# A recurrent layer on 128 partitions: half of the candidate's products with the kept part of the state are issued after the reset gate's products with the fresh part

## The diff under test

In each step the candidate's products with the turned kept part are issued in two halves: those of the first chunk of the contraction (k = 0) where they were, and those of the second (k = 1) behind the reset gate's products with the turned fresh part. No instruction is added or dropped.

```diff
                 pe.wait_ge(kept_turned, t + 1)
                 add_state(ps_s[:, 0, :], slice(0, CW), by_batch(keptT), half[:, 0], last=False)
-                add_state(ps_o[:, u, :], slice(CW, 2 * CW), by_batch(keptT), half[:, 1], last=False)
+
+
+                add_state(ps_o[:, u, :], slice(CW, 2 * CW), by_batch(keptT), half[:, 1], range(1), last=False)
                 pe.wait_ge(fresh_turned, t + 1)
                 add_state(ps_s[:, 0, :], slice(0, CW), by_batch(freshT), whh[:, R]).then_inc(reset_gates, 1)
+                add_state(ps_o[:, u, :], slice(CW, 2 * CW), by_batch(keptT), half[:, 1], range(1, KC), last=False)
                 add_state(ps_o[:, u, :], slice(CW, 2 * CW), by_batch(freshT), whh[:, N]).then_inc(cand_gates, 1)
                 pe.wait_ge(state_ready, t + 1)
                 add_state(bank_z(u), slice(0, CW), stateT[:, 1 - u], whh[:, Z]).then_inc(update_gates, 1)
```

## The program it belongs to

```python
def cell(h, x):
    gi = x @ W_ih + b_ih
    gh = h @ W_hh + b_hh
    i_r, i_z, i_n = jnp.split(gi, 3, axis=-1)
    h_r, h_z, h_n = jnp.split(gh, 3, axis=-1)
    r = jax.nn.sigmoid(i_r + h_r)
    z = jax.nn.sigmoid(i_z + h_z)
    n = jnp.tanh(i_n + r * h_n)
    h_new = (1.0 - z) * n + z * h
    return (h_new, h_new)
_, hs = jax.lax.scan(cell, initial_state, xs)
...
x = x + attention(hs)
x = x + mixture_of_experts(causal_conv(x))
```

## Baseline

| what | value |
|---|---|
| time before, median of 3 runs | 393.13 us (392.51 to 393.22) |
| the profiled execution's own time | 394.06 us |
| its span in the profile | 392.2 us |
| PE busy | 376.6 us, 96% |
| DVE busy | 312.5 us, 80% |
| ACT busy | 249.1 us, 64% |
| POOL busy | 232.6 us, 59% |
| granted TensorE clock | 9 tenths or more in every slice |

### One profiled run, no edit

One profiled execution on the slowest core, in us unless ns is written; L12 is line 12 of the kernel. 1 busy time (PEld: TensorE's weight loads), 2 busy tenths in 40 slices (PEclk: granted clock), 3 DMA queues, 4 the chain that ended last, 5 costly groups with the idle time before them and its releaser, 6 DMA issues.

```text
span 392.2 us, 17793 instructions
## 1 busy us (share of the span) xinstructions
PE 376.6 (96%) x7477; PEld 276.1 (70%) x7477; DVE 312.5 (80%) x749; ACT 249.1 (64%) x513; POOL 232.6 (59%) x179
## 2 busy tenths in 40 slices
PE   7889998999999999999999999999999999999995
PEld 3788887864766665665675675675667699888884
DVE  2577777778988968878788788698678997988886
ACT  3468888766796586586586585684777645344442
POOL 9345777757966369669669669579999600000000
PEclk9999999999999999999999999999999999999999
DMA  7492000030011001101101102000000000000000
GB/s 272 141 385 99 0 0 0 0 107 2 3 55 29 28 0 53 53 0 53 53 0 56 51 0 77 30 0 27 27 3 2 1 3 2 2 29 27 0 27 27
DMA packets 6132, 16.90 MB, mean 43 GB/s; under 512 B 992, under 2 KB 2528, under 8 KB 5728
## 3 DMA queue, kind: packets, MB, share of 16 engines
q1 hardware_dynamic: 5696, 16.45, 11.8%
q10 hardware_dynamic: 416, 0.16, 0.2%
HBM read 15.57 MB, written 1.05 MB: 42 GB/s over the span
## 4 chain that ended last, share of the span: by engine, by line
PE 75%; DVE 13%; ACT 4%; issue 3%; POOL 2%; DMA 2%; DVEq 0%; ACTq 0%
PE ps_qk L412 10%; PE ps_qk L414 10%; PE ps_qk L413 10%; PE ps_s L542 7%; PE ps_o L558 6%; PE ps_s L430 5%; PE ps_o L430 4%; PE ps_o L412 3%; PE ps_o L414 3%; PE ps_o L413 3%; PE ps_s L412 3%; PE ps_s L414 3%; PE ps_s L413 3%; DMA xT<-x_t_dram 2%; PE ps_s L423 2%
## 5 line engine op out<-in xcount | busy, mean ns | idle before, releaser
L1342 POOL TENSOR_TENSOR arena<-arena 128x1024 f32<-128x1024 f32 x32 | 75.7, 2367 | 45.4 <-DVE arena L1024 45.2
L811 ACT COPY k_bd<-arena 32x1024 f32<-32x1024 f32 x64 | 66.9, 1045 | 5.5 <-POOL arena L1342 4.6
L1020 DVE TENSOR_TENSOR arena<-ps_qk,tab 128x1024 f32<-128x1024 f32 x32 | 38.9, 1216 | 26.1 <-PE ps_qk L414 26.0
L835 ACT COPY p_bd<-turned 32x512 f32<-32x512 f32 x64 | 39.4, 616 | 25.8 <-DVE turned L1053 25.0
L412 PE MATMUL ps_qk<-hs_hi,w_lo 128*128 128x512 f16 (+2 forms) x132 | 48.9, 374 | 0.4 <-DVE hs_lo L1112 0.3
L413 PE MATMUL ps_qk<-hs_lo,w_hi 128*128 128x512 f16 (+2 forms) x132 | 48.9, 373 | 0.0
L414 PE MATMUL ps_qk<-hs_hi,w_hi 128*128 128x512 f16 (+2 forms) x132 | 48.9, 373 | 0.0
L412 PE MATMUL ps_s<-o_hi,w_lo 128*128 (+1 forms) x128 | 34.9, 273 | 0.3 <-DVE arena L1235 0.3
L412 PE MATMUL ps_o<-w_hi,hs_lo 128*128 128x256 f16 x128 | 34.9, 273 | 0.2 <-ACT v_s L828 0.2
L413 PE MATMUL ps_o<-w_lo,hs_hi 128*128 128x256 f16 x128 | 34.9, 273 | 0.0
L414 PE MATMUL ps_o<-w_hi,hs_hi 128*128 128x256 f16 x128 | 34.9, 273 | 0.0
(11 more groups left out here) (175 smaller groups left out, 1045.5 us busy)
## 6 DMA issues: line engine op xcount, KB each, us to landing
raw_qk<-w_qk_dram SPq DMA_DIRECT2D x6, 512.0 KB, 3.3
arena<-w_first_dram SPq DMA_DIRECT2D x1, 2520.0 KB, 10.3
arena<-w_first_dram SPq DMA_DIRECT2D x1, 2100.0 KB, 15.4
raw_v<-w_v_dram SPq DMA_DIRECT2D x7, 256.0 KB, 2.6
raw_o<-w_o_dram SPq DMA_DIRECT2D x7, 256.0 KB, 2.5
w_gru<-w_conv_dram SPq DMA_DIRECT2D x1, 1024.0 KB, 4.7
xT<-x_t_dram SPq DMA_DIRECT2D x1, 896.0 KB, 8.6
w_gru<-w_ih_dram SPq DMA_DIRECT2D x1, 768.0 KB, 4.4
```

The lines of the kernel that those rows point to most:

```text
L811: last = nc.scalar.copy(k_bd[rows, :, half * BH:(half + 1) * BH, h, :], k_s[rows, :, half * BH:(half + 1) * BH, :])
L835: last = nc.scalar.copy(p_bd[part, half, :, STEPS * b:STEPS * (b + 1)], turned[part, half, :, :])
L1020: nc.vector.tensor_tensor(into[:, 0].rearrange("p a b t -> p (a b) t"), src.rearrange("p a b t -> p (a b) t"), over(cos, 2 * BH), ALU.mult)
L1342: nc.gpsimd.tensor_tensor(into, both[:, 0], both[:, 1], ALU.add).then_inc(qk_rotated, 1)
```

## On the chip

The kernel now needs 0.55% more time.

| | kernel before | changed kernel |
|---|---|---|
| median | 393.18 us (392.51 to 394.17, 6 runs) | 395.38 us (394.95 to 395.71, 6 runs) |
| ratio | | 1.0055, 95% interval 1.0044 to 1.0066 |
| profiled execution's own time, span | 394.06 us, 392.2 us | 395.14 us, 393.3 us |

A forecast was written before the change was run, and what follows sets the result against it. The prediction took the recurrence's closed loop as the bound, with TensorE's five back-to-back products and the update gate's tanh releasing the next kept part. 31 steps of 0.07 us gave 393.1 + 2.2 = 395.3 us, range 394.3 to 396.2.

The forecast's parts named there:

- a full group hides the fresh part's transpose, and half of it does not: TensorE in each recurrence step: full group hides the wait to within 0.03 us; half a group leaves 0.08 us waiting.
- the update gate's sum has no slack: End of each step: update products end, tanh starts 0.06 us later, next kept part follows; the 0.08 us delay passes through.
- the gain at the reset gate: Reset gate's products with the fresh part, each step: 0.03 us earlier, but the other half group comes after them.
- the size per step: Recurrence step: candidate's and update gate's products end 0.08 us later; 0.07 taken, as rows are read to 0.01 us.
- the candidate's sum has no slack: Candidate's products in each step: end 0.08 us later, and like the update gate's have no slack.
- The rival, that the reset gate sets VectorE's start and gains 0.9 us: VectorE's chain: reset's tanh starts it, update gate has slack; 0.03 us gained per step, 392.2 us; faster by over 0.2%: 0.06.
- 31 steps of 0.07: Whole recurrence: 31 steps, the first excepted as its fresh part is early, at 0.07 us each, 2.2 us in all.

## Afterwards

### Why the prediction was right in direction and total, and where its steps missed

**The cause.** The change makes a step of the recurrence 0.052 us longer (2.273 to 2.326 us), because TensorE runs out of work before the turned fresh part arrives, and the update gate's sum, behind the moved products, comes 0.05 us later. With all eight products moved instead of four the step was 0.167 us longer and the kernel took 398.57 us. With the gap filled by four added products (0.11 us of work), the step grew by only 0.061 us over the changed kernel, and the reset gate's first load moved by 0.03 us. With half of the update gate's products left out of the changed kernel, it took 393.64 us, level with the 393.41 us of the kernel before beside it, although reset gate and candidate stood as in the changed kernel. Delaying the update gate's products alone in the kernel before, by 0.11 to 0.12 us, made the step 0.114 us longer. So the gap is the origin and the update gate is the path; both are shown by runs.

**Right: that a full group hides the fresh part's transpose, and half of it does not.** Forecast was a wait of 0.08 us on TensorE. In the trace of the changed kernel the half group's share is used up at 62.45 (62.34 + 0.11) and the next group starts at 62.53, 0.08 us later; and of 0.11 us of products added there, 0.08 moved nothing behind them.

**Right: the update gate's sum has no slack.** Its tanh starts 0.06 us after its last product in both kernels, and the kept product 0.10 us after the tanh ends. What the tanh lost the step lost.

**Missed: the gain at the reset gate, and with it the size per step.** The forecast was that the fresh products start 0.03 us earlier, that the later sums come 0.08 us later, and that 0.07 of this counts. They did start 0.03 earlier, but the reset gate's sum was ready 0.06 earlier: its tanh moved from 1.25 to 1.19 us into the step. A group that starts on an idle TensorE took 0.43 us from first load to last end (62.53 to 62.96), where one that follows another took 0.46 (61.99 to 62.04 + 0.41 in the kernel before). The ends of matmuls are modelled by the profile, but the tanh's start moved by the same 0.06. The sum per step is then 0.11 of moved products less 0.06, which is 0.05, and 0.052 was measured. The same account gives the others, each against the kernel before: with one product moved the reset sum was not earlier, 0.0275 (0.026 measured); with all eight moved, 0.22 - 0.06 = 0.16 (0.167); with the gap filled, 0.11 - 0 (0.114).

**Missed: that the candidate's sum has no slack.** The prediction said of both the candidate's and the update gate's products that they have none. The candidate's had at least 0.055 us: with the update gate's products halved in the unchanged kernel the step fell from 2.273 to 2.218 us and the kernel to 392.01 us, against 393.60 beside it. The change did not use that slack up. With the update gate relieved in the changed kernel the step fell from 2.326 to 2.279 us, so 0.047 us were left. The change moved the candidate's path back by 0.061 us (2.218 to 2.279) and the update gate's by 0.052, and the update gate's, the later of the two before and after, set the step.

**The rival, that the reset gate sets VectorE's start and gains 0.9 us.** That way had the reset gate's tanh set when VectorE begins, and the update gate with slack. The reset gate did get earlier, by 0.06 us, twice what was forecast, and earned nothing, because VectorE's first operation also needs the candidate's sum, and the update gate had no slack. In the waits its idle time went from the reset's tanh (6.5 us in the stretch) to the candidate's products (7.8 us). The Trainium skill, Perfetto Trace Analysis, Identifying Dependency Chains, says that an instruction that waits on several engines may have separate semaphore instructions put ahead of it. The profile of the kernel before has 0.04 us of VectorE's sequencer (L983) in its chain between the candidate's products and that operation, so the trace agrees: one named releaser is not the only one. From the view of the chain that ended last, in the stretch 58 to 64 us of the kernel before (start us, us, what):

```profile
62.45 0.27 PE ps_o L430 x16
...
62.74 0.04 DVEq L983
...
62.83 0.23 DVE cand L984
```

In this stretch the chain goes by the candidate's products and never by the update gate's tanh, although it was the tanh that held the step: with the update gate's products halved the step fell, in both kernels. Where two paths end within 0.05 us of each other, the profile's chain alone can name the wrong one.

**The total was nearer than its parts, and that is partly luck.** The forecast of 2.2 us came from 31 steps of 0.07. The steps that paid were 30, as the second took 3.29 us in both kernels; 30 of 0.052 are 1.6 us, which is what the traces show (71.5 to 73.1 us). The medians differ by 2.2 us with an interval of 1.7 to 2.6; against the 393.41 us that 22 later runs of the kernel before gave, it is 2.0. What lies between 1.6 and 2.0 or 2.2 isn't settled by the traces. The head, ahead of the first step's end, is of that size: the first kept part's transpose started between 11.6 and 12.5 us in the eight traces, one of each kernel.

### What to carry to other kernels

In a recurrence like this one, work issued ahead of a wait is free only while it covers the wait. Before moving a piece behind the wait, compare what stays in front with the time to the release, and expect the moved piece to cost its full length less what the waiting group really gains. An earlier sum is worth something only if its consumer waits for nothing later: list each consumer's operands and ask which comes last. To learn which of two paths that end close together carries a delay, shorten one and delay one, each by itself, and read the period of a step rather than the kernel's time, which also holds the start's variation.

### What the runs showed of the hardware that was not expected

- A group of 8 products that starts on an idle TensorE is done 0.03 us sooner after its first load than one that follows another back to back (0.43 against 0.46 us), so a gap of 0.08 us cost 0.05. With one product of eight moved, the group started within 0.01 us of where it was and its tanh was no earlier, so this holds where the gap was 0.08 us or more.
- Products that write 32 of the 128 partitions overlap: 16 matmuls of 0.22 us each take 0.41 us together. The Trainium skill, TensorE: Matmul & The Clock Gate, Part 3: Packing small matmuls, says that matmuls on different tiles of the array run at the same time. By that rule, the trace agrees.
- Two products can cost as much as four. The products go through the four blocks of channels in turn. Two added products, blocks 0 and 1 only, ahead of a group of eight delayed that group's tanh by 0.11 to 0.12 us, about the time that four in full turn take (0.11). With the last block's product taken out of a group, the next group started less than 0.01 us earlier (0.714 us into the step against 0.722, in the mean). A guess that no run isolates is that a product waits for its own block's predecessor.
- The granted clock was 0.997 to 1.000 of full speed in all these kernels, the 2.4 GHz level, with or without the gap.
